# Statistics of V and of the long filter's result taken inside the inverse, and the last copies of the projection in another order

**Profiler page.** How to read it: one execution, slowest core, us unless ns; L and a number is a source line. 1 busy time by engine, 2 the same in 40 slices (tenths; PEclk the granted TensorE clock), 3 DMA queues, 4 the chain that set the end, 5 groups by cost and what they waited for, 6 DMA issues and landing times. The chain is left out here.

```text
span 512.5 us, 13204 instructions
## 1 busy us (share of the span) xinstructions
PE 416.6 (81%) x5049; PEld 330.8 (65%) x5049; DVE 306.9 (60%) x822; ACT 242.4 (47%) x511; POOL 135.4 (26%) x166
## 2 busy tenths in 40 slices
PE   2759999979954898889999988975999926509995
PEld 2658999646554877677887666662445625509994
DVE  5954554568773386677545565558178886734551
ACT  2616676464742388887422000045557424307763
POOL 4476555100002296000000000020022322733554
PEclk9999999977976599999979999996988655558998
DMA  7754533300000000000000000009100009464400
GB/s 260 215 159 117 146 98 75 83 1 1 0 0 4 3 5 4 4 4 5 1 3 0 1 1 0 2 17 211 42 0 1 1 0 290 151 165 131 130 32 5
DMA packets 27390, 30.32 MB, mean 59 GB/s; under 512 B 7671, under 2 KB 20900, under 8 KB 27329
## 3 DMA queue, kind: packets, MB, share of 16 engines
q1 hardware_dynamic: 22672, 22.04, 16.2%
q0 software_dynamic: 3008, 6.34, 4.0%
q10 hardware_dynamic: 1648, 1.10, 0.9%
HBM read 17.48 MB, written 9.49 MB: 53 GB/s over the span
## 5 line engine op out<-in xcount | busy, mean ns | idle before, releaser
L354 ACT ACTIVATE hT<-bank,w1s 128x128 f32<-128x128 f32 x184 | 52.5, 368 | 25.6 <-PE bank L282 25.4
L282 PE MATMUL bank<-xT,w1s 128*128 128x128 f32 x368 | 51.2, 284 | 0.0
L292 PE MATMUL bank<-W,hT 128*128 x368 | 48.9, 276 | 0.9 <-ACT hT L354 0.8
L282 PEld LDWEIGHTS bank<-xT,w1s 128*128 128x128 f32 x368 | 47.3, 201 | 0.0
L1183 DVE TENSOR_TENSOR d_BD<-bank,quarter 128x2048 f32<-128x2048 f32 x16 | 36.7, 2291 | 16.5 <-PE bank L869 16.5
L292 PEld LDWEIGHTS bank<-W,hT 128*128 128x128 f32 x368 | 44.8, 192 | 1.4 <-issue 1.4
L1081 ACT ACTIVATE d_BD<-d_TP 32x512 f32<-32x512 f32 x64 | 40.5, 634 | 0.9
L475 DVE COPY w1s<-W 128x516 f32 x46 | 21.0, 459 | 31.8 <-issue 24.4
L201 POOL DMA_INDIRECT xsort<-xr,pos x32 | 31.4, 980 | 30.7 <-DVE pos L424 21.8
L1522 POOL TENSOR_TENSOR m_DSQ<-DEL 128x512 f32<-128x512 f32 x4 | 4.1, 1039 | 105.0 <-POOLq L876 102.4
L208 POOL DMA_INDIRECT out<-Y,xs x23 | 22.6, 983 | 32.8 <-DVE Y L486 32.2
(11 more groups left out here) (297 smaller groups left out, 967.5 us busy)
## 6 DMA issues: line engine op xcount, KB each, us to landing
xs<-xsort SPq DMA_DIRECT2D x46, 129.0 KB, 2.1
W<-in_L_ffn_w SPq DMA_DIRECT2D x2, 2048.0 KB, 10.0
xsort<-pad SPq DMA_DIRECT2D x9, 129.0 KB, 4.6
xsort<-pad ACTq DMA_DIRECT2D x8, 129.0 KB, 3.9
xr<-in_L_attn_x SPq DMA_DIRECT2D x4, 256.0 KB, 5.1
xr<-xnext SPq DMA_DIRECT2D x4, 256.0 KB, 4.0
m_pairs<-FS SPq DMA_DIRECT2D x4, 256.0 KB, 5.1
m_pairs<-firT SPq DMA_DIRECT2D x4, 256.0 KB, 5.0
```

The lines of the kernel that those rows point to most:

```text
L282: mm = pe.matmul(pH[t % 2][:, j * P:(j + 1) * P], w1s[:, t % NB, j * P:(j + 1) * P], xT[:, t, :], start=True, stop=True)
L292: mm = pe.matmul(pY[t % 2][:, 0:D], hT[:, t % 2, j, :], W2[:, bass.ds(e, 1), j, :], start=(j == 0), stop=(j == FC - 1))
L354: act.activation(hT[:, t % 2, j, :], pH[t % 2][:, j * P:(j + 1) * P], ACT.Gelu, bias=w1s[:, t % NB, F + j:F + j + 1]).then_inc(h_ready, 1)
```

**Starting point.**

- median of three executions: 516.58 us
- the profiled execution: 514.2 us, of which the span is 512.5 us
- mean granted TensorE clock: 0.866 of full speed
- busy share: PE, DVE, ACT, POOL: 81%, 60%, 47%, 26%
- end of the projection: about 154.8 us
- key products and squared sums of the queries: 155 to 177 us, granted clock 0.84 and then 0.50
- inverse, first to last mask: 179.3 to 236.6 us; PE busy 8.31 of the 10 us from 190, DVE 7.36, ACT 9.09
- scores, 250 to 260 us: PE busy 9.77 of 10 us, DVE 5.94, ACT 2.96
- scan: 271.5 to 333.4 us
- statistics of the mixing: 342.8 to 363.6 us; DVE busy 10.88 of the 11.2 us from 344, PE 4.16
- gate: PE first busy at 355.26 us, busy all of 362 to 396 us

**Task.**

```python
x = x + 0.5 * ffn(layernorm(x))
# attention layer, on layernorm(x)
q = short_conv(x @ Wq); k = short_conv(x @ Wk); v = short_conv(x @ Wv)   # 4 taps, SiLU
beta = sigmoid(x @ Wb)
def delta_rule(q, k, v, beta, chunk=32):
    q = l2norm(q); k = l2norm(k); v = v * beta; kb = k * beta
    A = -tril(kb @ k.T, -1)                       # per chunk and head
    T = solve_triangular(eye - A, eye)            # the inverse
    u = T @ v; w = T @ kb
    def step(S, (qi, ki, ui, wi)):                # the scan over 32 chunks
        attn = tril(qi @ ki.T)
        u_i = ui - wi @ S
        return S + ki.T @ u_i, qi @ S + attn @ u_i
branches = [fir(v, fir_s), fir(v, fir_l), delta_o, v]     # 3 taps, 31 taps
def stats(p):                                     # over the 32 columns of a head
    return mean(p), sqrt(clip(mean(p * p), 1e-8)), max(p)
hmid = gelu(concat([x] + [stats(p) for p in branches] + branches) @ W1 + b1)
w = floored_softmax((hmid @ W2 + b2) / temp)
o = rmsnorm(sum(w[i] * branches[i])) * onorm_w
x = x + o @ Wo
x = x + 0.5 * ffn(layernorm(x))
```

**Patch.** In the projection the turned values that are shifted by 32 (DEL) are copied out by ACT among the turned keys, and the unshifted ones (V) come behind them, on DVE as before; the square of the queries is made in two halves. In `attn_delta` the squared sums of the queries go between the key products on PE. The squares of V and of the long filter's result are made by POOL, and DVE takes their sums and the largest values at fixed steps of the inverse and, four of them, in the scores; the scan has none left, and ACT's square of V is gone. `attn_mix` keeps the statistics of the short filter's result and of the delta rule's.

```diff
@@ -558,7 +558,7 @@
         kT_psum, kT_taken = sem("kT_psum"), sem("kT_taken")
-        raw_psum, raw_taken = sem("raw_psum"), sem("raw_taken")
+        raw_psum, raw_taken, del_taken = sem("raw_psum"), sem("raw_taken"), sem("del_taken")
         key_bank = [banks[i] for i in (0, 1, 3, 4)]
@@ -646,22 +646,30 @@
-                def raw_value(i):
-                    g, back = i // 2, (SHIFT, 0)[i % 2]
-                    if i < 2:
-                        pe.wait_ge(v_ready, NG - 1 + i)
-                    else:
-                        pe.wait_ge(raw_taken, i - 1)
+                def raw_value(g, bank, back):
                     for t in range(TB):
...
                         b, o = n * P // L, n * P % L - back
-                        tr = pe.transpose(banks[6 + i % 2][:, t * P:(t + 1) * P], VP[:, b, PAD + o:PAD + o + P], ident[:])
+                        tr = pe.transpose(bank[:, t * P:(t + 1) * P], VP[:, b, PAD + o:PAD + o + P], ident[:])
                     tr.then_inc(raw_psum, 1)
...
-                for i in range(2 * NG):
-                    turn_key(i)
-                    raw_value(i)
+                for g in range(NG):
+                    turn_key(2 * g)
+                    pe.wait_ge(v_ready, NG - 1)
+                    if g > 0:
+                        pe.wait_ge(del_taken, g)
+                    if g == NG - 1:
+                        pe.wait_ge(v_ready, NG)
+                    raw_value(g, banks[6], SHIFT)
+                    turn_key(2 * g + 1)
+                for g in range(NG):
+                    if g == 1:
+                        pe.wait_ge(del_taken, NG)
+                    if g >= 2:
+                        pe.wait_ge(raw_taken, g - 1)
+                    raw_value(g, banks[7 - g % 2], 0)
@@ -712,15 +720,25 @@
                 act.activation(rn[:], rn[:], ACT.Sqrt).then_inc(krn_ready, 1)
+                def square_query(b):
+                    act.wait_ge(q_ready, b + 1)
+                    act.activation(QSQ[:, b * L // P:(b + 1) * L // P, :], by_tile(QT[:, b * L:(b + 1) * L]), ACT.Square)
+                def take_shifted(g):
+                    act.wait_ge(raw_psum, g + 1)
+                    act.activation(DEL[:, tiles(g), :], by_tile(banks[6][:]), ACT.Copy).then_inc(del_taken, 1)
                 value(2)
                 silu(0, 0)
+                square_query(0)
                 value(3)
-                for i in range(2 * NG):
-                    take_key(i)
-                    if i == 3:
+                for g in range(NG):
+                    take_key(2 * g)
+                    take_shifted(g)
+                    take_key(2 * g + 1)
+                    if g == NG - 2:
                         silu(0, 1)
-                act.wait_ge(q_ready, B)
-                act.activation(QSQ, by_tile(QT[:]), ACT.Square)
+                square_query(1)
@@ -775,9 +793,9 @@
                 convolve(0, 1)
-                for i in range(2 * NG):
-                    ve.wait_ge(raw_psum, i + 1)
-                    ve.tensor_copy((DEL, V)[i % 2][:, tiles(i // 2), :], by_tile(banks[6 + i % 2][:])).then_inc(raw_taken, 1)
+                for g in range(NG):
+                    ve.wait_ge(raw_psum, NG + g + 1)
+                    ve.tensor_copy(V[:, tiles(g), :], by_tile(banks[7 - g % 2][:])).then_inc(raw_taken, 1)
@@ -820,7 +838,6 @@
         UT = TMP
-        VSQ = BD[:, 0, :, :]
         U = mem["XN"]
@@ -843,7 +860,11 @@
         fl_psum, fl_taken = sem("fl_psum"), sem("fl_taken")
-        vsq_ready = sem("vsq_ready")
+        sq_read = sem("sq_read")
+        SQUARES = 2
+        HALF = NT // 2
+        VSQ = mem["XN"][:, 0:HALF, :]
+        FSQ = [mem["XN"][:, HALF + k * TB:HALF + (k + 1) * TB, :].rearrange("p t (u c) -> p t u c", c=C) for k in range(2)]
         qss_psum, qss_ready, qrn_ready = sem("qss_psum"), sem("qss_ready"), sem("qrn_ready")
@@ -877,6 +898,7 @@
             def _(pe):
+                heads_of = cst["blk"][:].rearrange("p (h c) -> p h c", h=NH)[:, :, 0]
                 for g in range(NG):
@@ -887,6 +909,10 @@
                     mm.then_inc(at_psum, 1)
+                    for t in range(g * TB, (g + 1) * TB):
+                        mm = pe.matmul(QSS[:, t * NH:(t + 1) * NH], QSQ[:, t, :], heads_of, start=True, stop=True)
+                mm.then_inc(qss_psum, 1)
@@ -925,11 +951,6 @@
-                heads_of = cst["blk"][:].rearrange("p (h c) -> p h c", h=NH)[:, :, 0]
-                for t in range(NT):
-                    mm = pe.matmul(QSS[:, t * NH:(t + 1) * NH], QSQ[:, t, :], heads_of, start=True, stop=True)
-                mm.then_inc(qss_psum, 1)
                 for i in range(STEPS):
@@ -992,7 +1013,7 @@
                 pe.wait_ge(wt_ready, NG)
-                pe.wait_ge(pool_made, 3)
+                pe.wait_ge(pool_made, SQUARES + 2 + NH + 1)
@@ -1107,8 +1128,6 @@
-                act.wait_ge(ut_psum, NG)
-                act.activation(VSQ, V[:], ACT.Square).then_inc(vsq_ready, 1)
                 for g in range(NG):
@@ -1146,6 +1165,19 @@
                                  mem["beta"][:].rearrange("p t h -> p (t h)").unsqueeze(2).to_broadcast([P, NT * NH, DK]), ALU.mult).then_inc(pool_made, 1)
+                gp.wait_ge(short_fir, n)
+                for k in range(2):
+                    if k > 0:
+                        gp.wait_ge(sq_read, 2)
+                    v = V[:, k * HALF:(k + 1) * HALF, :]
+                    gp.tensor_tensor(VSQ[:], v, v, ALU.mult).then_inc(pool_made, 1)
+                for h in range(NH):
+                    gp.wait_ge(fir_taken, h + 1)
+                    if h >= 2:
+                        gp.wait_ge(sq_read, 4 + h - 1)
+                    f = FLt[:, :, h * C:(h + 1) * C].rearrange("p (t u) c -> p t u c", t=TB)
+                    gp.tensor_tensor(FSQ[h % 2][:], f, f, ALU.mult).then_inc(pool_made, 1)
                 gp.wait_ge(tz_psum, STEPS)
@@ -1173,6 +1205,31 @@
+                def v_max(c):
+                    part = slice(c * TB, (c + 1) * TB)
+                    ve.tensor_reduce(mem["ST"][:, part, 1, 3, :], V[:, part, :].rearrange("p t (h d) -> p t h d", h=NH), AX.X, ALU.max)
+                def v_squares(c):
+                    part = slice(c * TB, (c + 1) * TB)
+                    ve.wait_ge(pool_made, SQUARES + c // 2 + 1)
+                    ve.tensor_reduce(mem["ms"][:, part, 3, :], VSQ[:, c % 2 * TB:(c % 2 + 1) * TB, :].rearrange("p t (h d) -> p t h d", h=NH),
+                                     AX.X, ALU.add).then_inc(sq_read, 1)
+                def fl_max(h):
+                    ve.wait_ge(fir_taken, h + 1)
+                    ve.tensor_reduce(mem["ST"][:, :, 1, 1, h], FLt[:, :, h * C:(h + 1) * C], AX.X, ALU.max)
+                def fl_squares(h):
+                    ve.wait_ge(pool_made, SQUARES + 2 + h + 1)
+                    ve.tensor_reduce(mem["ms"][:, :, 1, h].rearrange("p (t u) -> p t u", t=TB), FSQ[h % 2][:], AX.X, ALU.add).then_inc(sq_read, 1)
+                beside = {0: (v_max, 0), 1: (v_max, 1), 2: (v_max, 2), 3: (v_max, 3), 5: (fl_max, 0), 8: (fl_max, 1), 9: (v_squares, 0),
+                          10: (v_squares, 1), 12: (v_squares, 2), 13: (v_squares, 3), 14: (fl_max, 2), 15: (fl_squares, 0)}
                 for i in range(STEPS):
@@ -1183,6 +1240,8 @@
                         add(i - 1)
+                    if i in beside:
+                        beside[i][0](beside[i][1])
                 add(STEPS - 1)
@@ -1214,6 +1273,12 @@
                         take_u0(g - 1)
+                    if g == 0:
+                        fl_squares(1)
+                        fl_max(NH - 1)
+                    if g == 1:
+                        fl_squares(2)
+                        fl_squares(3)
                 take_u0(NG - 1)
@@ -1227,23 +1292,12 @@
                     ve.tensor_tensor(SB[:, b, :], banks[2 + b][:, 0:P], cst["blk"][:], ALU.mult).then_inc(s_ready, 1)
-                def v_stats(c):
-                    part = slice(c * TB, (c + 1) * TB)
-                    ve.tensor_reduce(mem["ST"][:, part, 1, 3, :], V[:, part, :].rearrange("p t (h d) -> p t h d", h=NH), AX.X, ALU.max)
-                    ve.tensor_reduce(mem["ms"][:, part, 3, :], VSQ[:, part, :].rearrange("p t (h d) -> p t h d", h=NH), AX.X, ALU.add)
...
                     state(1, n)
-                    if n % 8 == 7:
-                        if n == 7:
-                            ve.wait_ge(vsq_ready, 1)
-                        v_stats(n // 8)
                 for g in range(NG):
@@ -1273,7 +1327,7 @@
         wpair = sb("wpair", [P, 2, NP, P])
-        SQ = sb("SQ", [P, 2, 2, TB, P])
+        SQ = sb("SQ", [P, 2, TB, P])
         DSQ = sb("DSQ", [P, 2, TB, P])
@@ -1304,8 +1358,6 @@
-        tok = [FSt, FLt, DEL, V]
         def half(hp):
@@ -1424,14 +1476,13 @@
                 def branches(c):
-                    if c >= 2:
-                        act.wait_ge(sq_read, (c - 2) * 2 + 2)
```

(17 more changed lines are left out.)

**Outcome.** The kernel now needs 1.8% less time.

The changed kernel took 508.97 us, the median of ten executions from 505.00 to 516.22 us; the kernel before, on the same chip, 518.92 us. The ratio is 0.982, with a 95% interval from 0.9774 to 0.9865: 1.8% less time. The profiled execution has a span of 506.6 us.

A forecast was written before the change was run, and what follows sets the result against it. The prediction saw four stretches, each with a limit of its own: projection's end, scan, mixing, and inverse with scores. It summed 516.6 - 4 - 1.4 + 1.5 = 512.7 us, said 512.3 us for a higher clock, range 508.5 to 516.0 us.

The forecast's parts named there:

- The projection: End of the projection: ACT takes the shifted values, so PE's 4.29 us wait behind DVE's convolution goes; 4 us gained.
- the squared sums only move between the key products, worth nothing: Scores' key products: the queries' squared sums, 7 us on PE, only change place; at granted clock 0.50 worth nothing.
- The scan: Scan: three steps with two reductions, 2.46 us against 1.99 us, delay the chain, the fourth falls into a wait; 1.4 us gained.
- The mixing: Mixing: DVE loses eight reductions (5.4 us), ACT four squares, but PE's gate begins upon a transfer; nothing gained.
- The inverse: Inverse and scores: twelve reductions, 8.2 us, mostly fit DVE's waits, four lie in the scores; late masks may cost 1.5 us.
- The strong way to the other side: Inverse: reductions hold up masks, full 0.68 us for each of sixteen (10.9 us), giving 522 us; slower by over 1% 0.07.
- Denser PE work before the inverse may raise the clock: Before the inverse: denser PE work may raise the granted clock a little, taking the forecast from 512.7 to 512.3 us.

**Why the direction was right and half of the gain was missed.**

The prediction said 512.3 us, 0.8% faster, out of -4 us (projection), -1.4 us (scan), +1.5 us (inverse and scores), -0.4 us (a higher clock) and 0 for the rest; it held a change within 1% for likelier (0.55) than a gain of over 1% (0.38). The kernel got 1.8% faster: the ratio to the kernel before is 0.982, with an interval from 0.9774 to 0.9865, and 508.97 us. That this time lies within the forecast range of 508.5 to 516.0 us is in part luck: the kernel before took 518.92 us beside it and not the 516.58 us that the forecast started from, and 0.982 of the latter is 507.3 us. The main cause is waits of PE in two places ahead of the inverse that went away (5.0 us less in the first stretch, 3.8 us in the second), not the statistics which the change is named after.

**The projection was right in mechanism and up to 1 us too small.** PE had stood 4.29 us because the copy that frees its bank sat on DVE behind a convolution. With ACT taking those copies, the stretch from the first turned key to the next block fell from 16.3 to 11.3 us, and to 11.2 us with this part of the change alone, which measured a ratio of 0.992. The forecast had the last copies on DVE through near 151 us, 12.2 us behind the first turned key; they were through 10.9 us behind it. Part of the difference is the granted clock in this stretch, 0.79 before and 1.00 after: in two other executions of the old form, at 0.89, the stretch took 15.6 us, and in one of the new form, at 0.92, 11.6 us, which leaves 4.0 us at nearly the same clock.

**The step that failed: "the squared sums only move between the key products, worth nothing".** That counted PE's work, 7.0 us, which did stay nearly the same (four times 1.87 us). It left out that PE was idle among the key products. The trace before had bursts of 1.93 us with 1.53 us of idle time between them, put down to "issue" (PE waited for nothing that the profile shows), and 2.47 us once. All but one, of 2.17 us, are gone: the time from the first key product to the first mask was 24.2 us before, 19.7 us with the sums alone moved between the groups, 20.8 us with them in the middle of each group, and 20.4 us in the changed kernel; with the sums left behind the keys it was 24.5 to 24.7 us in three kernels that had other parts of the change.

```profile
GB/s 0 26 0 0 0 0 0 26 0 0 0 0 0 26 0 0 0 0 26 0 0 0 0 0 0 26 0 0 0 0 0 0 0 0 0 0 0 0 0 0
DMA packets 5, 0.08 MB, mean 3 GB/s; under 512 B 0, under 2 KB 0, under 8 KB 0
...
q8 instruction: 5, 0.08, 1.3%
```

All five packets are the instruction queue's; 0.08 MB in five is 16 KB each. They lie in the slices that begin at about 155.6, 159.4, 163.1, 166.3 and 170.6 us, one for each burst. The page "Runtime: NRT & Kernel Launch" of the Trainium skill, section "Instruction fetch mechanics", says that instructions come in blocks of 16 KiB, 256 instructions, and the trace agrees, with bursts of 128 pairs. It also says that the cost of crossing a block is mostly hidden; here it was not, 1.53 us each time. By this reading the small key products, 32 x 32, use up a block in less time than the next takes to come. Eight records of the squared sums with their loads take 1.87 us at that clock, and let the supply catch up: the three groups of key products behind them, each of which had had a wait of 1.53 us in it, run without one. When the sums were put into the middle of a group, the one wait left moved with the count: after 126 matmul records, sums counted, in place of at the group's end. So the bank's hand-over at the group's end is not its cause. That the wait is the arrival of instructions is inferred from the count and the packets; no row names it.

**The scan was right.** The step with the first two reductions took 2.46 us, and takes 2.00 us without them; the scan fell from 62.2 to 60.6 us (1.6 us; 1.4 were counted). Putting eight reductions back into the changed kernel brought 62.2 us back.

**The mixing was right: it gave nothing.** Eight reductions and four squares fewer, and the gate began 12.4 us after the mixing in place of 12.5 us, since a transfer starts it. PE's wait for that transfer grew from 3.72 to 5.86 us.

**The inverse was right in size.** The forecast put 1.5 us on inverse and scores together, for sixteen reductions of 0.68 us, 10.9 us of DVE work. The two traces show 1.8 us more in the inverse and 0.9 us more in the scores. From first to last mask it took 57.3 to 58.4 us in five kernels without them and 59.1 to 59.6 us in three with them: 1.3 us for twelve, since DVE's waits for PE took in the rest. The cost of the four in the scores can't be read: that stretch took 34.4 to 39.2 us without them and 35.3 to 39.9 us with them, as the granted clock fell to 0.50 for a shorter or longer time in each. The strong way to the other side, a full 0.68 us for each, did not come about.

**"Denser PE work before the inverse may raise the clock" gave nothing there.** The clock fell to 0.50 at 154.8 us, 3.0 us behind the first key product, where it had fallen at 157.1 us, 2.0 us behind it, and stayed there until after the first mask in both. It then rose after 20.4 us in place of 23.8 us; it was 20.3 to 20.4 us too in both kernels with only the sums moved, and 23.7 to 23.8 us with the projection's or the statistics' part alone, but also 23.8 us in the changed kernel with reductions put back into its scan. What a shorter time at 0.50 gives the inverse can't be told from these runs: its 59.1 us were the same with the statistics' part alone.

**What stays open.** The stretches add up to 7.6 us, a ratio of 0.985, inside the measured interval. But the statistics' part alone measured 0.993 (0.988 to 0.998) where 0.998 to 1.003 had been expected from its stretches. A link by way of the clock was tried: PE's pauses for the scan's reductions might call up the lower clock. The kernel before with only those reductions left out measured 0.993 (0.988 to 0.999) for 1.6 us, but from five of twelve executions; all twelve average 0.999 of the kernel before's nine up to 524.5 us. With reductions put back into the changed kernel's scan the total should have risen by over 0.7% of the time. It measured 0.978 (0.966 to 0.989) against 0.982, from three of six executions; all six average 0.988, and the changed kernel's ten, taken the same way against the kernel before's six up to 521.6 us, 0.986. That is too coarse to tell 0.7% from the 0.3% of the pauses alone. Of 34 executions of the three kernels without reductions in the scan none took over 529 us, and 15 of 53 of the kernel before did; of the others that had them, five of 21 did, and none of the last ten. Whether the statistics' part gives something beyond its stretches was not settled.

**What to carry to other kernels.**

Idle time put down to "issue" that comes back after the same number of records, here 128 matmuls with their loads, points to a limit of supply. Slow instructions that have to run anyway then cost less when they are mixed in among the fast ones: the squared sums take 7.0 us of PE, and moving them gave back 4.5 us. A copy that frees a bank of PE should not share its engine with a long operation ahead of it (PE stood idle 4.29 us here). Work put on an engine's waits can cost little of itself (here 1.3 of 8.2 us in the inverse), and work taken off an engine ahead of a transfer that starts the next stage can give nothing (the gate, 12.4 us after 12.5 us). Before a gain in one stretch is read from two traces, compare the granted clock in it: here it made up to 1 of 5 us.

**What the runs showed of the hardware that was not expected.**

- PE took 1.93 us for 256 instructions (128 weight loads and 128 matmul records) of 32 x 32 at a granted clock of 0.50, but got the next 256 only 3.46 us after the last ones. With slower instructions among them, 272 went by in 3.66 us without a wait (161.81 to 165.47 us with the sums between the groups).
- The granted clock stayed 0.50 from 155 to 165 us in the changed kernel with PE busy 9.7 of the 10 us, and from 160 to 170 us in the kernel before with PE busy 5.4 of the 10 us. The profiled execution with the sums in the middle lost the higher clock inside the scan: 0.77 from 300 to 310 us, 0.50 to 350 us, and its scan took 78.0 us in place of 62.2 us.
